# Moving four of the eight opening inverse square roots from GpSimd to VectorE, and the shared expert's parts to later places

## What was changed

Groups 4 to 7 of the opening no longer get their inverse square root from GpSimd's power: VectorE computes it for all 16 columns at once by a bit trick and three Newton steps, twelve operations chained by a semaphore, behind the statistics of the last groups, which are taken earlier (two groups with each of steps 1 and 2). GpSimd computes groups 0 to 3 ahead of its first scatter. The shared parts go 0, 0, 1, 2, 2, 2, 2, 2 with the eight groups, five in the gap (as before, but other ones) and eight behind the first experts, of which four come ahead of the attention's opening on VectorE and four within it. The attention's constants are prepared at group 3 and no longer at group 0.

```diff
@@ -27,6 +27,13 @@
 CAP = N + P
 X_LOADS = ((0, 1), (1, 2), (2, 4), (4, G))
 AHEAD = 3
+STATS_AT = {-3: (0,), -2: (1,), -1: (2,), 0: (3,), 1: (4, 5), 2: (6, 7)}
+BY_DVE = 4
+NEWTON = 3
+MAGIC = float(0x5F3759DF)
+DVE_RSTD_STEPS = 3 + 3 * NEWTON
+SHARED_FROM = 2
+PREPARE_AT = 3
 WARM = 16
 NB = NT + E - 1
 NBL = NB + 1
@@ -51,9 +58,12 @@
 DOWN = HH
 
 SHARED_PARTS = [(0, 0)] + [part for g in range(G) for part in ((g, 1), (g + 1, 0), (g, DOWN)) if part[0] < G]
-PER_STEP = 2
-EARLY = PER_STEP * (G - 1)
+FILL = (0, 0, 1, 2, 2, 2, 2, 2)
+EARLY = sum(FILL)
 LATE = EARLY + 5
+REST = SHARED_PARTS[LATE:]
+REST_DVE = {-4: REST[4:6], -3: REST[6:7], -2: REST[7:]}
+REST_PE = {-3: REST[6:7], -2: REST[7:]}
 
 ROUTE_STEPS = 7
 RSTD_STEPS = 2
@@ -109,7 +119,7 @@
         pad_base = sb("pad_base", [P, E])
         upto = sb("upto", [P, E, E])
         block_no = sb("block_no", [P, NBL])
-        minus_half = sb("minus_half", [P, 2 * TPG])
+        minus_half = sb("minus_half", [P, TPG])
         minus_one = sb("minus_one", [P, TPG])
         pads = sb("pads", [P, WIDE])
         hank_b = sb("hank_b", [P, P])
@@ -135,6 +145,7 @@
         scale = {k: sb("scale_" + k, [P, NT]) for k in "fa"}
         shift = {k: sb("shift_" + k, [P, NT]) for k in "fa"}
         scale_more = sb("scale_more", [P, NT])
+        square = sb("square", [P, (G - BY_DVE) * TPG])
 
 
         top = sb("top", [P, TPG])
@@ -197,6 +208,7 @@
         bn_done = {k: sem("bn_done_" + k) for k in "fa"}
         stats = {k: sem("stats_" + k) for k in "fa"}
         rstd_done = {k: sem("rstd_done_" + k) for k in "fa"}
+        dve_rstd = sem("dve_rstd")
         normed = {k: sem("normed_" + k) for k in "fa"}
         turned = {k: sem("turned_" + k) for k in "fa"}
         xnT_ready = sem("xnT_ready")
@@ -250,7 +262,10 @@
         def parts_at(f, k, i):
 
             if f == 0:
-                return SHARED_PARTS[PER_STEP * (k - 1) + i:][:1] if 1 <= k < G else []
+                if not valid(k):
+                    return []
+                first, middle = sum(FILL[:k]), (FILL[k] + 1) // 2
+                return SHARED_PARTS[first + i * middle:first + (FILL[k] if i else middle)]
             if not valid(k):
                 return []
             if k == G - 1:
@@ -367,18 +382,21 @@
             last_row = pool.to_reg(E * CAP - 1)
             last_token = pool.to_reg(N - 1)
 
-            def rstd(kind, n, k, groups=1):
-
-                s, w = rstd_done[kind], groups * TPG
-                at = slice(k * TPG, k * TPG + w)
-                pool.wait_ge(stats[kind], n + groups)
+            def rstd(kind, n, k):
+
+                s = rstd_done[kind]
+                at = slice(k * TPG, (k + 1) * TPG)
+                pool.wait_ge(stats[kind], n + 1)
+                if kind == "f" and n >= G:
+                    pool.wait_ge(dve_rstd, DVE_RSTD_STEPS)
+                    n -= G - BY_DVE
                 sc = scale[kind][:, at]
-                nc.gpsimd.tensor_tensor(sc, var[kind][:, at], minus_half[:, 0:w], ALU.pow).then_inc(s, 1)
+                nc.gpsimd.tensor_tensor(sc, var[kind][:, at], minus_half[:], ALU.pow).then_inc(s, 1)
                 pool.wait_ge(s, n * RSTD_STEPS + 1)
                 if kind == "a":
                     nc.gpsimd.tensor_tensor(scale_more[:, at], sc, minus_one[:], ALU.subtract)
                 nc.gpsimd.tensor_tensor(shift[kind][:, at], sc, minus_mean[kind][:, at],
-                                        ALU.mult).then_inc(s, groups * RSTD_STEPS - 1)
+                                        ALU.mult).then_inc(s, 1)
 
             def scatter(f, k):
 
@@ -394,12 +412,8 @@
 
             def first_ffn(k):
                 if k < 0:
-                    rstd("f", k + AHEAD, k + AHEAD)
-                elif k in (1, 3):
-                    rstd("f", k + 2, k + 2, groups=2)
-                elif k == 4:
-                    rstd("f", k + 3, k + 3)
-                if valid(k):
+                    rstd("f", k + BY_DVE, k + BY_DVE)
+                else:
                     scatter(0, k)
 
             def middle(k):
@@ -440,9 +454,7 @@
             nc.gpsimd.iota(pads[:, C:C + 1].bitcast(I32), [[0, 1]], base=N, channel_multiplier=0,
                            **small).then_inc(table_const, 1)
             pool.wait_ge(const_made, 3)
-            for k in range(-AHEAD, 1):
-                first_ffn(k)
-            for k in range(1, G):
+            for k in range(-BY_DVE, G):
                 first_ffn(k)
             experts(0)
             steps(middle, 4)
@@ -454,7 +466,12 @@
         def _(act):
             def norm(kind, n, k, dst, at):
 
-                act.wait_ge(rstd_done[kind], (n + 1) * RSTD_STEPS)
+                if kind == "f" and BY_DVE <= n < G:
+                    act.wait_ge(dve_rstd, DVE_RSTD_STEPS)
+                elif kind == "f" and n >= G:
+                    act.wait_ge(rstd_done[kind], (n - G + BY_DVE + 1) * RSTD_STEPS)
+                else:
+                    act.wait_ge(rstd_done[kind], (n + 1) * RSTD_STEPS)
                 for t in range(TPG):
                     i = k * TPG + t
                     nc.scalar.activation(dst[:, at * TPG + t, 0:C], xres[:, i, :], ACT.Identity,
@@ -546,7 +563,7 @@
 
             def first_ffn(k):
                 front(0, k)
-                if k == 0:
+                if k == PREPARE_AT:
                     act.wait_ge(small_in, 16 * 4)
                     nc.scalar.activation(decay[:, 1:2], decay[:, 0:1], ACT.Tanh, scale=0.5).then_inc(tanh_done, 1)
 
@@ -554,9 +571,15 @@
             steps(first_ffn, 1)
             before_experts(0)
             experts(0)
-            for g, part in SHARED_PARTS[LATE:]:
+            for g, part in REST[:6]:
                 shared(0, g, part)
-            steps(lambda k: front(1, k), 3)
+
+            def middle(k):
+                front(1, k)
+                for g, part in REST_PE.get(k, ()):
+                    shared(0, g, part)
+
+            steps(middle, 3)
             before_experts(1)
             experts(1)
 
@@ -585,6 +608,29 @@
                 nc.vector.tensor_scalar(cols(var[kind], k), m[:, :, 1], EPS, None, ALU.add)
                 nc.vector.tensor_scalar(cols(minus_mean[kind], k), m[:, :, 0], -1.0, None,
                                         ALU.mult).then_inc(stats[kind], 1)
+
+            def rstd_of_rest():
+
+                at = slice(BY_DVE * TPG, NT)
+                v, y, step = var["f"][:, at], scale["f"][:, at], [0]
+
+                def link(ins):
+                    step[0] += 1
+                    ins.then_inc(dve_rstd, 1)
+                    if step[0] < DVE_RSTD_STEPS:
+                        dve.wait_ge(dve_rstd, step[0])
+
+                dve.wait_ge(stats["f"], G)
+                link(nc.vector.tensor_scalar(square[:].bitcast(I32), v.bitcast(I32), 1, None,
+                                             ALU.logical_shift_right))
+                link(nc.vector.tensor_scalar(y.bitcast(I32), square[:].bitcast(I32), -1.0, MAGIC, ALU.mult, ALU.add))
+                for _ in range(NEWTON):
+                    link(nc.vector.tensor_tensor(square[:], y, y, ALU.mult))
+                    link(nc.vector.scalar_tensor_tensor(out=square[:], in0=square[:], scalar=-0.5, in1=v,
+                                                        op0=ALU.mult, op1=ALU.mult))
+                    link(nc.vector.scalar_tensor_tensor(out=y, in0=square[:], scalar=1.5, in1=y,
+                                                        op0=ALU.add, op1=ALU.mult))
+                link(nc.vector.tensor_tensor(shift["f"][:, at], y, minus_mean["f"][:, at], ALU.mult))
 
             def add_half(k, what, done):
 
@@ -667,7 +713,8 @@
             def front(f, k):
                 n, q = f * G + k, k % 2
 
-                kind, later = ("f", k + AHEAD) if f == 0 else ("a", k + 4)
+                kind, laters = ("f", STATS_AT.get(k, ())) if f == 0 else ("a", (k + 4,))
+                later = laters[0] if laters else G
                 if f == 0 and valid(later):
                     load = [i for i, (lo, hi) in enumerate(X_LOADS) if lo <= later < hi][0]
                     dve.wait_ge(x_in[load], 16)
@@ -682,6 +729,10 @@
                     shared(f, g, part)
                 if valid(k):
                     place_rows(n, k, q)
+                for more in laters[1:]:
+                    stats_of(kind, more, more)
+                if f == 0 and k == max(STATS_AT):
+                    rstd_of_rest()
                 if k == G - 1:
                     pads_behind(f)
                 for g, part in parts_at(f, k, 1):
@@ -717,8 +768,8 @@
                 add_first(k)
                 front(1, k)
 
-                if k < -2:
-                    shared(0, *SHARED_PARTS[k + 2])
+                for g, part in REST_DVE.get(k, ()):
+                    shared(0, g, part)
 
             def pads_behind(f):
 
@@ -850,7 +901,7 @@
             before_experts(0)
```

(19 more changed lines are left out.)

## The program it belongs to

```python
def _layernorm(x, eps=1e-05):
    m = jnp.mean(x, axis=-1, keepdims=True)
    v = jnp.var(x, axis=-1, keepdims=True)
    return (x - m) / jnp.sqrt(v + eps)

def ffn(x_, up, gate, down, router, w_up_s, w_gate_s, w_down_s):     # C = 128, H = 256, E = 8
    idx = jnp.argmax(x_ @ router.T, axis=-1)
    onehot = jax.nn.one_hot(idx, E)
    u = jnp.einsum('bc,ehc->ebh', x_, up)
    g = jnp.einsum('bc,ehc->ebh', x_, gate)
    ye = jnp.einsum('ebh,ech->ebc', jax.nn.silu(g) * u, down)
    ys = jax.nn.silu(x_ @ w_gate_s.T) * (x_ @ w_up_s.T) @ w_down_s.T
    return jnp.einsum('ebc,be->bc', ye, onehot) + ys

def attn(x, bind_key, unbind_key, gate, decay):
    bound = circ_conv(x, bind_key)
    hologram = jnp.einsum('ts,bsd->btd', causal_powers_of(sigmoid(decay)), bound)
    return x + gate * circ_corr(hologram, unbind_key)
```

## Baseline

| | before |
|---|---|
| device time, median of 3 runs | 341.08 us (338.7 to 360.22) |
| the profiled execution's own time | 342.64 us |
| its span | 340.9 us |
| mean granted TensorE clock | 0.907 |
| TensorE matmul busy | 272.8 us (80%) |
| VectorE busy | 184.4 us (54%) |
| ScalarE busy | 159.7 us (47%) |
| GpSimd busy | 171.9 us (50%) |

### Its profile

How to read it: one execution, slowest core, us unless ns; L and a number is a source line. 1 busy time by engine, 2 the same in 40 slices (tenths; PEclk the granted TensorE clock), 3 DMA queues, 4 the chain that set the end, 5 groups by cost and what they waited for, 6 DMA issues and landing times.

```text
span 340.9 us, 6662 instructions
## 1 busy us (share of the span) xinstructions
PE 272.8 (80%) x1802; PEld 222.4 (65%) x1802; DVE 184.4 (54%) x752; ACT 159.7 (47%) x374; POOL 171.9 (50%) x223
## 2 busy tenths in 40 slices
PE   6798996589979897884399999989805987879980
PEld 2465773278979897844376667666504987879980
DVE  4647554444634544526997888564540554444550
ACT  3544541046644645323577677443111664445630
POOL 6456875503555463543352677445740343554664
PEclk9679999979989997997859999899965998989996
DMA  7931111334222120018000111112446433333110
GB/s 192 367 154 47 41 50 54 114 81 95 66 72 75 50 73 25 29 41 217 0 2 1 48 56 57 47 49 78 143 157 177 121 95 91 86 100 110 34 40 15
DMA packets 27060, 28.56 MB, mean 84 GB/s; under 512 B 4711, under 2 KB 23533, under 8 KB 26768
## 3 DMA queue, kind: packets, MB, share of 16 engines
q1 hardware_dynamic: 21968, 17.51, 18.3%
q0 software_dynamic: 5056, 10.63, 9.1%
HBM read 15.70 MB, written 13.34 MB: 85 GB/s over the span
## 4 chain that ended last, share of the span: by engine, by line
PE 66%; issue 9%; DVE 7%; another core or an unknown queue 5%; DMA 5%; POOL 2%; ACT 2%; SPq 1%; POOLq 0%; DVEq 0%; ACTq 0%
PE bank L956 22%; PE bank L881 14%; PE bank L966 11%; PE bank L889 8%; PE bank L902 4%; PE bank L908 3%; PE bank L947 3%; DVE scanned L603 2%; DMA rows<-in_x 2%; PE bank L867 2%; DMA back<-returned 1%; DVE st_f L575 1%; DVE rows L591 1%; ACT xnT L475 1%
## 5 line engine op out<-in xcount | busy, mean ns | idle before, releaser
L956 PE MATMUL bank<-xsT,wgu 128*128 128x128 f32 x624 | 89.4, 289 | 15.6 <-issue 14.4
L956 PEld LDWEIGHTS bank<-xsT,wgu 128*128 128x128 f32 x624 | 81.2, 203 | 19.1 <-issue 17.8
L391 POOL DMA_INDIRECT dispatched<-rows,slot x64 | 63.2, 987 | 33.0 <-issue 19.8
L881 PE MATMUL bank<-xnT,gu 128*128 128x512 f32 x128 | 66.6, 648 | 1.3 <-issue 1.3
L800 DVE TENSOR_TENSOR eh<-eg,bank 128x256 f32<-128x256 f32 x78 | 32.9, 421 | 64.2 <-ACT eg L537 40.9
L418 POOL DMA_INDIRECT returned<-ey,token x39 | 37.9, 971 | 45.7 <-DVE ey L813 28.6
L418 POOL DMA_INDIRECT out<-ey,token x39 | 37.9, 971 | 44.7 <-DVE ey L809 26.2
L537 ACT ACTIVATE eg<-bank 128x256 f32<-128x256 f32 x78 | 29.8, 382 | 50.3 <-PE bank L956 41.3
L509 ACT ACTIVATE wgu<-gu 128x512 f32 x78 | 48.4, 626 | 8.6 <-issue 8.2
L966 PE MATMUL bank<-wdn,eh 128*128 128x128 f32 x312 | 49.7, 286 | 2.6 <-DVE ey L809 1.4
L484 ACT ACTIVATE sg<-bank 128x512 f32<-128x512 f32 x32 | 18.9, 593 | 67.3 <-PE bank L881 41.0
(11 more groups left out here) (99 smaller groups left out, 298.2 us busy)
## 6 DMA issues: line engine op xcount, KB each, us to landing
xs<-dispatched SPq DMA_DIRECT2D x39, 130.0 KB
xs<-dispatched SPq DMA_DIRECT2D x39, 66.0 KB
gu<-in_gu SPq DMA_DIRECT2D x1, 2048.0 KB, 11.6
back<-returned SPq DMA_DIRECT2D x8, 256.0 KB, 4.9
dispatched<-pads SPq DMA_DIRECT2D x9, 130.0 KB
dn<-in_dn SPq DMA_DIRECT2D x1, 1024.0 KB, 11.4
dispatched<-rows,slot POOLq DMA_INDIRECT x64
returned<-ey,token POOLq DMA_INDIRECT x39
```

What stands on the lines that cost most here:

```text
L391: nc.gpsimd.indirect_dma_start(dispatched[f][:, :], bass.IndirectOffsetOnAxis(slot[:, i:i + 1], 0), rows[:, i, 0:width(f)], None, bounds_c ...
L881: last = nc.tensor.matmul(ps[:], gu[:, SHARED, at:at + P], xnT[:, g, :], start=True, stop=True)
L956: last = nc.tensor.matmul(bank[4 + b % GR][:, c * P:(c + 1) * P], wgu[:, b % GR, c * P:(c + 1) * P], xsT[:, b // 2 % TURNS, b % 2, :], sta ...
```

## Expected

Two chains side by side, GpSimd's 32 scatters and the route, were taken to bound the front up to the first expert matmul at 73.66 us. The sum was 341 - 7 + 2 = 336 us, range 329.5 to 341.5.

## On the chip

Run time went up by 2.0%.

The changed kernel is slower. Its median is 349.45 us (343.95 to 354.53, 10 runs) against 340.57 us (337.57 to 360.22, 10 runs) of the kernel before; the ratio is 1.0202, with a 95% interval of 1.0129 to 1.0274. Ratios and intervals in this text compare only the fast executions of each kernel, since both kernels also fall into a slower state, so they differ from the quotients of the medians (1.026 here); the profiled executions are of both kinds. The predicted 336 us, with 329.5 to 341.5, lies on the other side.

The account below looks back on a forecast made before the run.

Parts of the forecast that it names:

- 7 us won in the front: Front, up to the experts: loads of sorted rows begin near 62.5 us and not 69.58, 7 us less.
- I give back 2 us: Attention's opening: VectorE must wait for a gate/up half TensorE makes only behind the first turn; 2 us lost.
- The prediction's own case for the other side: Newton chain and early statistics delay choices, engines stall late in the front, moved parts hold attention's scan 4 us: 343 us.
- That TensorE idles there anyway: Behind the experts: three added parts, about 5.5 us of TensorE and 2 us of VectorE, fall where TensorE idles.
- the loads of sorted rows begin near 62.5 us: End of the front: the pads follow the earlier route, so these loads start near 62.5 us and not 69.58.
- as forecast (15): GpSimd in the front: all four of its powers come ahead of the first scatter, put at 15 us.
- 56 to 58: GpSimd in the front: scatters end at 15 + 41 = 56 us, with some waits 58 us.
- The prediction let it end 6 us earlier: Route's end in the front: about 6 us earlier, from the 3.62 us part and fewer parts, less what VectorE holds back.
- The prediction took the shared part of 3.62 us at 13.44 us for a plain cost: TensorE in the front: moving this part from ahead of the second group's logits helps the route, by 3.62 us.
- The prediction gave VectorE room for most of it: VectorE at groups 1 and 2: about 3 us Newton chain and 3 us earlier statistics, with room for most.

## Looking back

### Why the prediction was wrong

The prediction expected 336 us: 7 us won in the front, 2 us given back in the attention's opening. The kernel took 349.45 us against 340.57, a ratio of 1.0202 (1.0129 to 1.0274).

**The main cause is the order of the last group's two shared parts within the attention's opening.** VectorE runs in program order. In the changed kernel the product of the last gate/up half stands ahead of the first scan, and the addition of the last down product ahead of the second; but TensorE makes that half only behind the attention's first turn, and the down product behind the second. VectorE waited 3.07 and 2.78 us for them, and the first two scans lay 9.06 us apart instead of 5.48. With these two parts alone moved so in the kernel before, it took 351.04 us against 342.93, a ratio of 1.0288 (1.0175 to 1.0402). With them put back one step earlier in the changed kernel, the ratio fell from 1.0202 to 1.0034 (0.9953 to 1.0116). Over eight traces the stage from the returned rows to the second experts took 111.7 us in the mean with this order and 103.3 without.

**Two terms of the sum failed.** The 2 us given back in the opening were about 8, and this made the kernel slower. The 7 us won in the front were a loss of 1.7 us in the traces; this is the larger miss, and it took away what should have paid for the other.

**The step "I give back 2 us" saw the right wait and mis-sized it.** The wait ahead of the first scan cost more than twice that: counted from the load of the returned rows, the scan came after 15.44 us instead of 11.10. The second wait it left out, which cost 3.6 us more. Ahead of it TensorE, after idling 2.54 us for the first scan, did the down product at a lower clock (0.50 granted from 166 to 170 us), 3.37 us instead of 1.95. Nothing of this was won back: later scans mostly lie 9.19 us apart in both kernels, and the 8.4 us by which the second scan was late in the mean of the traces are the whole difference of the stage. The prediction's own case for the other side, an attention scan held up by 4 us and 343 us in all, had the first scan's size right and lacked the second.

**That TensorE idles there anyway, so that three more parts cost little, was right.** With all three still behind the experts, but in the old order, the first scan came 10.35 us after the load of the returned rows (11.10 before the change), and the kernel was at 1.0034 of the kernel before.

**The step "the loads of sorted rows begin near 62.5 us" failed too.** They began at 71.28 us (69.58 before). The power operations did go, and the first scatter started at 14.46 us, as forecast (15). But the last one ended at 67.93 us and not at 56 to 58, since GpSimd waited for slots (the places of a group's rows in the sorted order, the last step of the route), once for 7.27 us. The route (logits, choice, slots, then the pad rows) set the pace. The prediction let it end 6 us earlier; its pads were issued from 61.42 us, 1.6 us later than before. Three things held it.

- The clock. The prediction took the shared part of 3.62 us at 13.44 us for a plain cost ahead of the second group's logits. It was also what kept TensorE busy. With this part and two later ones moved away, TensorE had gaps of 0.8 us, and from 14 to 34 us its granted clock was 0.53 instead of 0.82: it stayed at 1.2 GHz until about 32 us, where before it had risen to 2.4 GHz by about 22. Gate/up halves in that stretch took 3.67 to 3.76 us instead of 1.96. The second group's logits came 3.7 us earlier, and by the fifth group 0.3 us of that was left (35.47 against 35.74 us); the wait for the Newton chain, named below, has a share in this that no run separates. Over all traces the clock of this stretch was 0.53 to 0.64 in the four kernels without these parts and 0.80 to 0.95 in the four with them. The Trainium skill says in "TensorE: Matmul & The Clock Gate", section "What's actually happening", that the throttled state is the default and activity releases it. The traces agree: before, TensorE was busy without a gap from 14 to 22 us, and then the clock rose.
- A hold. VectorE stood still for 4.66 us (4.85 before the change), the last 4.2 (3.5) of them with its logits on record as made, and ScalarE for 3.71 us, while GpSimd issued the scatters of the fifth and sixth group in one row. That row is there in both kernels, and in neither does a power operation stand within it. But in the changed kernel it starts at 40.72 us instead of 44.00, so the hold came at 46.00 to 50.66 us instead of 50.75 to 55.60, one group earlier in the work, and the last logits came at 55.75 us instead of 51.10. With a power operation of 1 us added between every two groups of scatters, the hold shrank to 1.2 us, the eight pad writes were issued in 5.49 us instead of 8.26, and the loads began at 65.09 us, near the forecast (one run, at 348.47 us; a second trace with the same pause has 65.09 us as well).
- The Newton chain. The prediction gave VectorE room for most of it. In the changed kernel ScalarE waited 6.52 us for the chain, until 30.32 us. Alone, with all parts at their old places, the chain made ScalarE wait 3.90 us, and the loads began at 73.63 us. In whole time this variant was at 1.0045 (0.9985 to 1.0105), so its cost is seen in the front and not proven at the end.

**What stays open** is whether a gain in the front reaches the end. With the pause and the old order together the loads began 4.5 us earlier than in the kernel before, and the median of four runs was 343.18 us against 342.93, too few to give an interval. The stages with the experts vary by some 6 us from trace to trace for the same code, so a gain of that size can be hidden or given back; these runs can't tell. Nor was the pause tried in the kernel before, which has the same row of eight scatters.

### What to carry to other kernels

When work is moved into a stage that one engine paces, draw that engine's program order beside the producer's: an item taken too early on the consumer, ahead of the step at which the producer makes it, puts its wait ahead of everything behind it. Here two such items cost 8 us, and nothing of it was won back. Filler work on TensorE isn't only a cost ahead of the critical matmuls; ask what clock is left when it is gone. And when an engine that issues DMAs gets ahead, look at what the others do during its longest row without a gap before counting the gain: here one more operation of 1 us between the groups brought the next stage forward by 6.2 us in the trace.

### What the runs showed of the hardware

Unexpected was the hold: engines that wait for no DMA went on late while GpSimd issued scatters. Four times in the two kernels ScalarE went on 1.4 to 1.7 us after the recorded end of the last scatter of a row of eight without a gap: at 55.66 us (scatter ended at 53.98) and 67.72 (66.26) before, at 52.12 (50.64) and 69.36 (67.93) in the changed kernel. The second of each, behind its last scatters:

```profile
67.72 1.09 ACT L484 ACTIVATE sg<-bank 128x512 f32<-128x512 f32 x2 [7.92 <-remote]
```

```profile
69.36 1.08 ACT L501 ACTIVATE sg<-bank 128x512 f32<-128x512 f32 x2 [7.80 <-remote]
```

The waits of 7.92 and 7.80 us are not all hold: ScalarE's input was made by TensorE until 62.66 us before and 64.43 in the changed kernel, so some 5 us of each remain. With a pause after every fourth scatter, in two traces, ScalarE's waits in these stretches ended with TensorE's own work. The length of the row isn't the whole rule: the first row of eight in the changed kernel, from 14.46 us, held VectorE only 0.82 us, and with the Newton chain alone ScalarE went on at 29.26 us, 1.5 us after its input was made and 1.1 us after a row of four had ended at 28.21. Twelve more instructions ahead on VectorE's stream did not move the hold by a group. What passes between the engines there isn't seen. The pause shows that the hold hangs on how GpSimd spaces its scatters; the way in which it does is not shown. The Trainium skill says in "Perfetto Trace Analysis", section "DMA Instruction — SWDGE (GPSIMD)", that the recorded end of such a DMA is the end of its descriptor generation and not of the data's movement. That agrees with the pause's trace, in which the last scatter ended at 63.58 us and the loads that wait for all scatters began at 65.09. Why an engine that waits for no DMA stands still is left open by these runs.
